# Six search rounds beside each chunk of a fused two-layer kernel's first FFN, and eight slots to a round after it

## The chip, the cores and the metric

One core of one Trainium2 chip runs the whole program. The metric is the device time of one execution in microseconds, as the median of the runs shown (three for the kernel before).

## The reference, cut to what matters

Sixteen sequences of 256 tokens with 128 features (4096 tokens, fp32) go through two layers.

```
xn = layernorm(x);  s = attention0(xn)            # 16 heads of width 8, one key/value head, full softmax
g  = silu(FFN0(xn))                               # shared expert 512 + 15 experts x 256, gelu, top 3 of 15 gates
x  = x + s * g
xn = layernorm(x)
scores = q k^T / sqrt(8), causal                  # attention 1: 16 heads
keep the 32 largest scores of each row, softmax over them, times v, times Wo, plus bo
g  = silu(FFN1(xn))                               # 8 experts x 512, silu(gate) * up, top 2 of 8
out = x + s * g
```

FFN0 computes all its experts for all tokens. FFN1 computes listed tiles of 512 tokens of one expert each. The top 32 of a row of scores in attention 1 are found on VectorE by four passes, each a MAX8 and a MATCH_REPLACE8.

## The kernel before, in words

The tokens are worked on in eight chunks of 512 (two sequences each). After a prologue (layer norm, FFN0's gates, the split of FFN0's first weights in a high and a low part), one Block holds everything, with one in-order program for each engine. All five programs walk through the same list of **frames**, made by `plan()`:

- An **F frame** holds steps of FFN0 of one chunk. Its 34 steps (tiles of 128 hidden units) are divided evenly over the chunk's F frames. A step is three fp32r products on TensorE (`up`, L799 to L801), a GELU on ScalarE (L1100), for 30 of the tiles a product with the gate on GpSimd (L1631), and a `down` product some tiles later (L808).
- An **X frame** holds steps of attention 0 of one chunk: 16 pairs of heads in two frames of eight. Scores (L886), their row maxima on VectorE (L1332), scores again turned (L898), exponentials (L1161), values (L936), output copies (L1181).
- A **G frame** comes after the last chunk. FFN1's 92 tile steps (`gate_up1`, `silu` at L1109 and L1110, `down1`) are spread over 26 of the G frames, from the seventh on. Its slots are numbered, and `SLOTS_G` says how many a frame has. The last nine frames also gather FFN1's rows for the output, a chunk per frame, on GpSimd's queue (`gather_chunk` L1732, `add_chunk` L1739, `finish_chunk` L1746 and L1748) with a SiLU on ScalarE (L1271).

Beside each frame, from the second F frame of chunk 1 on, runs one **round** of attention 1: a round is two "thirds" of a head group's causal scores (2/3 of a head group, 96 rounds in all, six per sequence, `ROUNDS`). In a round VectorE does `search` in eight pieces: piece 0 is the MAX8 of both thirds on the scores in PSUM and the scaled negative maxima (L1383, once per round), piece 1 the first MATCH_REPLACE8, pieces 2 to 7 the other passes, three for each third. `select` (L1371) then zeroes the exponentials of what was not found: the first third's after piece `SELECT_A`, the second third's after piece 7. In X frames GpSimd does the selections. The eight pieces are spread over the frame's steps, about 8/steps in each. In each frame TensorE makes the next round's scores (`scores1`, L853 and L858), turns the previous round's two thirds (`turn`, L907) and multiplies them by the values (`values1`, L922). ScalarE makes this round's exponentials (`exp1`, L1147), empties the turned thirds (`empty`, L1168) and copies outputs (L1177). At which share of a frame each of these stands is a table: `SCORES_AT`, `TURN_AT` (two thirds), `VALUES_AT`, `EXP_AT`, `QK_AT` (the projection of a head group for a later round, L955 to L956, L1197, L1202, split on GpSimd at L1769 and spread by ScalarE at L1132 `SPREAD_LAG` steps later), `V1_AT`, `O1_AT` (TensorE's turn of a sequence's outputs, read by VectorE at L1407 and L1409), `ATT1_AT`, `Y1_AT`.

The small work between two chunks is put at tile numbers of the next chunk's FFN0: turning the outputs of attention 0 (`O0_TILE`, L943), the square root of the variance (`STD_TILE`, L1252), the turned layer norm (`LN_TILE`), FFN1's router logits (`LOGITS_TILE`), its exponential one tile before `RANK_TILE` (L1255), the ranks (`RANK_TILE`, L1014 to L1021) and the weights one tile behind; then the projections of attention 0 (`Q0_TILE`, `K0_TILE`, `V0_TILE`). All these and attention 1's projections share one PSUM bank (`MI`).

GELU, exponential, SiLU and square root use different tables of ScalarE; a switch shows as ACT_TABLE_LOAD under the line of the function that needs it.

Of the kernel before, what the change touches and what calls it, by code (L numbers as in the profile page):

```python
# [57 lines left out]


F0_TILES = 16  # L60
FRAMES_F1, FRAMES_F, FRAMES_X = 4, 5, 2
SLOTS_G = 5
DOWN_LAG = 3
SPREAD_LAG = 2
FFN_FROM, FFN_FRAMES = 6, 26


SCORES_AT = dict(F=0.6, X=0.6, G=0.45)
TURN_AT = dict(F=(0.0, 0.3), X=(0.0, 0.3), G=(0.0, 0.3))
VALUES_AT = dict(F=(0.5, 0.8), X=(0.6, 0.75), G=(0.5, 0.8))  # L70

EXP_AT = dict(F=0.25, X=0.25, G=0.25)
QK_AT = dict(F=0.3, X=0.3, G=0.3)

V1_AT = (1, 0.15)
O1_AT = ((1, 0.45), (1, 0.9))
ATT1_AT, Y1_AT = (2, 0.1), (3, 0.0)

O0_TILE, STD_TILE, LN_TILE, LOGITS_TILE, RANK_TILE = (1, 3, 5, 7), 8, 10, 12, 15
Q0_TILE, K0_TILE, V0_TILE = (18, 21, 24, 25), 27, 32  # L80

SELECT_A = 6
POOL_SELECTS = "X"

PIECES_X = 5
# [41 lines left out]
def plan():  # L127
# [20 lines left out]
    first_g = len(frames)  # L148
    add("G", NCH, [list(range(SLOTS_G))] * (LAST + 1 - taken))

# [18 lines left out]
    for fr in frames:  # L169
# [6 lines left out]
        if r == V1_AT[0]:  # L176
            use(fr, fr.at(V1_AT[1]), ("v1", s))
        for q in range(2):
# [12 lines left out]
    n_steps = STEPS1 + DOWN_LAG + 2  # L191
    slot_of = [SLOTS_G * FFN_FROM + q * SLOTS_G * FFN_FRAMES // n_steps for q in range(n_steps)]
    step1 = {(first_g + u // SLOTS_G, u % SLOTS_G): q for q, u in enumerate(slot_of)}
    for j in range(LISTED):
        u = slot_of[PER_E1 * (j - 1) + 1] if j else slot_of[0] - 2
        use(g[u // SLOTS_G], u % SLOTS_G, ("x1", j))
    return frames, first_g, step1


def build(nc, A, out):  # L200
# [5 lines left out]
    with ExitStack() as ctx:  # L206
# [439 lines left out]
        for f, fr in enumerate(frames):  # L646
            if fr.kind == "X" and fr.first:
                uses += [("ffn", fr.chunk), ("m", fr.chunk, 0)]
            for k, u in enumerate(fr.steps):
# [6 lines left out]
                for m in range(2):  # L656
                    if fr.n and k == fr.at(VALUES_AT[fr.kind][m]):
                        outputs_before[1, 2 * fr.n - 2 + m] = n_out
# [79 lines left out]
        with nc.Block(no_gpsimd_drain=True) as blk:  # L738
# [49 lines left out]
            def _(pe):  # L788
# [245 lines left out]
                for f, fr in enumerate(frames):  # L1034
# [16 lines left out]
                    for k, t in enumerate(fr.steps):  # L1051
# [8 lines left out]
                        if (f, k) in step1:  # L1060
# [3 lines left out]
                            if 0 <= n1 - DOWN_LAG < STEPS1:  # L1064
                                down1(n1 - DOWN_LAG)
                        if follows is not None and k == (fr.at(SCORES_AT[fr.kind]) if fr.n is not None else len(fr.steps) - 1):
                            scores1(follows)
                        if fr.n:
                            for m in range(2):
                                if k == fr.at(TURN_AT[fr.kind][m]):  # L1070
                                    turn(2 * fr.n - 2 + m)
# [6 lines left out]
                        for m in range(2):  # L1078
                            if fr.n and k == fr.at(VALUES_AT[fr.kind][m]):
                                values1(2 * fr.n - 2 + m)  # L1080
# [11 lines left out]
            def _(act):  # L1092
# [181 lines left out]
                for f, fr in enumerate(frames):  # L1274
# [11 lines left out]
                    for k, t in enumerate(fr.steps):  # L1286
# [10 lines left out]
                        if fr.n:  # L1297
                            for m in range(2):
                                if k == fr.at(TURN_AT[fr.kind][m]):
                                    empty(2 * fr.n - 2 + m)  # L1300
                        if fr.kind == "X" and t % 2 and t >= 3:
                            output0(c, t // 2 - 1)
                        for m in range(2):
                            if fr.n and k == fr.at(VALUES_AT[fr.kind][m]):
                                output1(2 * fr.n - 2 + m)
                        later = [(name, left - 1) for name, left in later]
                        for name, left in later:
                            if left == 0:
                                spread(name[1])
                        later += [(name, SPREAD_LAG) for name in fr.has(k) if name[0] == "qk1"]  # L1310
                        for name in fr.has(k):
# [313 lines left out]
            def _(pool):  # L1625
# [146 lines left out]
                for f, fr in enumerate(frames):  # L1772
                    c = fr.chunk
                    for k, t in enumerate(fr.steps):
# [6 lines left out]
                        if fr.kind == "F":  # L1781
# [4 lines left out]
                            if c and 18 <= t < 18 + 2 * CT:  # L1786
                                tail_scatter(c - 1, t - 18)
                        if f == first_g + 3 and k == SLOTS_G - 1:
                            tail_slots(NCH - 1)
                            for n in range(2 * CT):  # L1790
                                tail_scatter(NCH - 1, n)
                        if (f, k) == (first_g + 4, SLOTS_G - 2):
                            for j in range(2):
# [97 lines left out]
```

## Time and profile before

| what | value |
|---|---|
| median of 3 runs (lowest, highest) | 2064.3 us (2060.77, 2065.52) |
| the profiled execution's own time | 2059.36 us |
| its span | 2057.6 us |
| mean granted TensorE clock | 0.885 |
| PE busy | 1606.8 us (78%) |
| DVE busy | 1487.6 us (72%) |
| ACT busy | 1348.4 us (66%) |
| POOL busy | 995.5 us (48%) |

PE, DVE, ACT and POOL are TensorE, VectorE, ScalarE and GpSimd. Busy shares are means over stages with different work, so the table of busy time by stage tells more than the page: cut at the starts of rounds, it shows which engine is full in which part. A wait for another engine costs only where the waiting engine is the one that sets the pace there.

### The profile page before, as it was taken

The numbers are of one execution on the slowest core, as the hardware profiler recorded it, in microseconds if no ns is written. First come the engines' busy times: TensorE is split into PE (matmuls) and PEld (weight loads), VectorE is DVE, ScalarE is ACT, GpSimd is POOL, SyncE is SP. The second block draws the span as 40 slices with busy tenths as digits, with TensorE's granted clock in tenths as the row PEclk, the third lists the DMA queues.
The fourth block names the chain that finished last, engine by engine and source line by source line (L and its number), as shares of the span: only waits on it lengthen the run. The fifth ranks groups of instructions, "written<-read, shape, count | busy, mean of one in ns | idle before, by whom it ended". The sixth has DMA issues, their size and how long they took to land. (4 is left out here: it accounts for less than half of the span.)

```text
span 2057.6 us, 37955 instructions
## 1 busy us (share of the span) xinstructions
PE 1606.8 (78%) x12094; PEld 1166.7 (57%) x12094; DVE 1487.6 (72%) x6699; ACT 1348.4 (66%) x2758; POOL 995.5 (48%) x897
## 2 busy tenths in 40 slices
PE   3799888988888888988988886678887878856243
PEld 3456455555555555555555554467777777744232
DVE  5124878778878768777888858968684867799654
ACT  2456768767767758667668665378886878844342
POOL 2343723723724713722723631357776777512664
PEclk9999999999999989999999998579998999955555
DMA  4232211211212201211211120112222222100111
GB/s 151 63 112 48 81 43 38 83 52 38 91 43 48 87 38 37 73 62 32 67 73 37 48 87 4 35 48 68 78 65 65 63 72 73 37 6 11 42 40 33
DMA packets 42920, 117.03 MB, mean 57 GB/s; under 512 B 7425, under 2 KB 16402, under 8 KB 41938
## 3 DMA queue, kind: packets, MB, share of 16 engines
q1 hardware_dynamic: 27312, 74.87, 11.5%
q0 software_dynamic: 12928, 38.55, 6.0%
q8 instruction: 98, 1.61, 0.3%
q10 hardware_dynamic: 2482, 1.19, 0.2%
q14 instruction: 100, 0.82, 0.1%
HBM read 102.00 MB, written 46.66 MB: 72 GB/s over the span
## 5 line engine op out<-in xcount | busy, mean ns | idle before, releaser
L1631 POOL TENSOR_TENSOR hb<-hb,gate 128x512 f32<-128x512 f32 x240 | 309.1, 1298 | 271.3 <-ACT hb L1100 270.4
L1364 DVE MATCH_REPLACE8 xr<-top,xr 128x96 f32<-128x96 f32 (+6 forms) x1344 | 402.3, 306 | 0.0
L1357 DVE MAX8 top<-xr 128x8 f32<-128x96 f32 (+6 forms) x1344 | 355.6, 310 | 8.2 <-DVE att L1409 7.0
L1332 DVE TENSOR_REDUCE mx<-ps 128x2 f32<-128x512 f32 x256 | 163.8, 686 | 168.9 <-PE ps L886 165.0
L808 PE MATMUL ps<-hb,w 128*128 128x512 f32 x544 | 282.1, 610 | 0.0
L1769 POOL TENSOR_TENSOR q<-full,high 128x256 fp32r<-128x256 f32 x64 | 47.6, 743 | 442.5 <-ACT high L1202 439.0
L907 PE MATMUL ps<-ident,e 128*128 128x128 f32 x768 | 140.7, 314 | 133.7 <-ACT pts L1168 81.2
L1100 ACT ACTIVATE hb<-ps,b 128x512 f32<-128x512 f32 x272 | 183.2, 683 | 92.2 <-PE ps L801 90.7
L1371 DVE SCALAR_TENSOR_TENSOR e<-xr,e 128x448 f32<-128x448 f32 (+1 forms) x164 | 147.6, 900 | 102.0 <-ACT e L1147 99.2
L799 PE MATMUL ps<-xhi,w1hi 128*128 128x512 f32 x272 | 174.5, 641 | 33.9 <-ACT hb L1100 26.5
L907 PEld LDWEIGHTS ps<-ident,e 128*128 128x128 f32 x768 | 104.4, 161 | 156.6 <-ACT pts L1168 90.4
L1147 ACT ACTIVATE e<-ps,nm 128x32 f32<-128x32 f32 (+7 forms) x512 | 150.2, 388 | 21.1 <-DVE xr L1364 20.1
L824 PE MATMUL ps<-w1lo,w1hi 128*128 128x256 f32 x368 | 118.3, 322 | 57.7 <-ACT hb L1110 38.5
L1168 ACT ACTIVATE pts<-ps 128x512 f32<-128x512 f32 x192 | 116.5, 607 | 67.1 <-PE ps L907 66.6
L1357 DVE MAX8 top<-ps 128x8 f32<-128x32 f32 (+7 forms) x512 | 119.3, 297 | 52.6 <-PE ps L858 47.5
L1161 ACT ACTIVATE hb<-ps 128x512 f32<-128x512 f32 x192 | 106.9, 597 | 58.0 <-PE ps L898 56.1
L898 PE MATMUL ps<-q,gate 128*128 128x256 f32 x512 | 114.2, 324 | 29.8 <-DVE mx L1332 25.4
L1364 DVE MATCH_REPLACE8 xr<-top,ps 128x96 f32<-128x96 f32 (+6 forms) x448 | 135.2, 311 | 0.1
L886 PE MATMUL ps<-gate,q 128*128 128x256 f32 x512 | 111.6, 329 | 20.4 <-DVE mx L1332 9.0
L808 PEld LDWEIGHTS ps<-hb,w 128*128 128x128 f32 x544 | 99.1, 195 | 28.9 <-issue 14.4
L1132 ACT ACTIVATE qbd<-q,group 128x256 fp32r<-128x256 f32 x256 | 108.9, 502 | 9.3 <-POOL q L1769 8.9
L858 PE MATMUL ps<-k,qbd 128*128 128x32 f32 (+7 forms) x512 | 113.5, 340 | 0.0
(252 smaller groups left out, 4153.4 us busy)
## 6 DMA issues: line engine op xcount, KB each, us to landing
gate<-gates_t SPq DMA_DIRECT2D x120, 256.0 KB, 3.2
raw<-in_w_dram SPq DMA_DIRECT2D x1, 2176.0 KB, 14.0
w<-in_w_dram SPq DMA_DIRECT2D x1, 2176.0 KB, 17.6
xall<-in_x_dram SPq DMA_DIRECT2D x4, 512.0 KB, 6.9
out_dram<-xall SPq DMA_DIRECT2D x8, 256.0 KB, 2.3
slots_x<-g,idx POOLq DMA_INDIRECT x64
w<-slots_y,slots POOLq DMA_INDIRECT x64
wq<-in_wq_dram ACTq DMA_DIRECT2D x2, 256.0 KB
```

The source lines that it names most:

```text
L799: nc.tensor.matmul(o, w1hi[:, f], xhi[:, :], start=True, stop=False)
L808: nc.tensor.matmul(ACC, w2[:, t, :], hb[:, t % HB, :], start=(t == 0), stop=False).then_inc(down_done, 1)
L824: nc.tensor.matmul(o, w_hi[j % 2][:, w], x1hi[j % 2][:, x], start=True, stop=False)
L907: last = nc.tensor.transpose(PT[:, m * P:(m + 1) * P], e1[:, n2 % 3, m * P:(m + 1) * P], ident[:, :])
L1100: nc.scalar.activation(hb[:, t % HB, :], ps[:, B_H0 + t % 2, :], ACT.Gelu, bias=b1[:, t:t + 1]).then_inc(act_done, 1)
L1147: last = nc.scalar.activation(e1[:, n2 % 3, c0:c0 + w], S1[:, m, c0:c0 + w], ACT.Exp, bias=nm1[:, m, i:i + 1], scale=SCALE)
L1168: nc.scalar.activation(pts[:, n2 % 2, :], PT, ACT.Copy).then_inc(pts_ready, 1)
L1332: nc.vector.reduce_max(mx0[:, u // 2 % 2, :, 32 * g + R_MAX], ps[:, slot_at["M", h] % 3, :].rearrange("p (q k) -> p q k", k=SEQ), AX_X).th ...
L1357: nc.vector.max(top, src).then_inc(top_found, 1)
L1364: nc.vector.match_replace(rest, top, src, TAKEN).then_inc(top_taken, 1)
L1371: nc.vector.scalar_tensor_tensor(out=e, in0=spaced(xr[:, n2 % 3, :], first, step, count, width), scalar=IS_TAKEN, in1=e, op0=ALU.is_lt, op ...
L1631: nc.gpsimd.tensor_tensor(h, h, gate[:, e % 4, :], ALU.mult).then_inc(gated, 1)
```

## The change

Only the tables that `plan()` and the five programs read are changed, and one length. F chunks from the third on have six F frames in place of five, so their steps are 5 or 6 in a frame instead of 6 or 7, and eight rounds run beside a chunk instead of seven. The number of rounds is fixed, so there are 42 G frames in place of 48. G frames have eight slots in place of five. The second third beside FFN0 is turned at six tenths of the frame in place of three, its values come at nine tenths, and the first third's values at three tenths.

```diff
-FRAMES_F1, FRAMES_F, FRAMES_X = 4, 5, 2
-SLOTS_G = 5
+FRAMES_F1, FRAMES_F, FRAMES_X = 4, 6, 2
+SLOTS_G = 8
 DOWN_LAG = 3
-SPREAD_LAG = 2
+SPREAD_LAG = 3
...
-SCORES_AT = dict(F=0.6, X=0.6, G=0.45)
-TURN_AT = dict(F=(0.0, 0.3), X=(0.0, 0.3), G=(0.0, 0.3))
-VALUES_AT = dict(F=(0.5, 0.8), X=(0.6, 0.75), G=(0.5, 0.8))
+SCORES_AT = dict(F=0.6, X=0.75, G=0.45)
+TURN_AT = dict(F=(0.0, 0.6), X=(0.0, 0.3), G=(0.0, 0.45))
+VALUES_AT = dict(F=(0.3, 0.9), X=(0.6, 0.75), G=(0.5, 0.8))
...
-QK_AT = dict(F=0.3, X=0.3, G=0.3)
-
-V1_AT = (1, 0.15)
+QK_AT = dict(F=0.3, X=0.15, G=0.3)
+
+V1_AT = (1, 0.0)
...
-O0_TILE, STD_TILE, LN_TILE, LOGITS_TILE, RANK_TILE = (1, 3, 5, 7), 8, 10, 12, 15
-Q0_TILE, K0_TILE, V0_TILE = (18, 21, 24, 25), 27, 32
-
-SELECT_A = 6
+O0_TILE, STD_TILE, LN_TILE, LOGITS_TILE, RANK_TILE = (0, 2, 4, 6), 8, 9, 12, 14
+Q0_TILE, K0_TILE, V0_TILE = (18, 20, 22, 25), 27, 31
+
+SELECT_A = 5
```

**ACT beside FFN0, around the router's exponential (`ex<-dif`, L1255), chunk 2.** Before:

```order
420 L1147 ACT_TABLE_LOAD
421 L1147 ACTIVATE e<-ps,nm 128x32
422 L1147 ACTIVATE e<-ps,nm 128x96
423 L1147 ACTIVATE e<-ps,nm 128x256
424 L1147 ACTIVATE e<-ps,nm 128x160
425 L1147 ACTIVATE e<-ps,nm 128x224
426 L1255 ACTIVATE ex<-dif 128x32
427 L1100 ACT_TABLE_LOAD
428 L1100 ACTIVATE hb<-ps,b 128x512
```

Now:

```order
444 L1147 ACTIVATE e<-ps,nm 128x256
445 L1197 ACTIVATE full<-ps,cols 128x256 x2
446 L1202 ACTIVATE high<-full,parts 128x256 x2
447 L1100 ACT_TABLE_LOAD
448 L1100 ACTIVATE hb<-ps,b 128x512
449 L1255 ACT_TABLE_LOAD
450 L1255 ACTIVATE ex<-dif 128x32
451 L1100 ACT_TABLE_LOAD
452 L1100 ACTIVATE hb<-ps,b 128x512
453 L1168 ACTIVATE pts<-ps 128x512
```

The router's exponential no longer follows the round's exponentials directly: a GELU stands between them, and the exponential has a table load of its own ahead of it and GELU's behind.

**POOL from the last product of FFN1 (`more<-hb`, L1637) to the first gather (`w<-slots_y`, L1732).** `q` and `k` (L1769) are the splits of one projection. Before:

```order
647 L1637 TENSOR_TENSOR more<-hb 128x512
648 L1769 TENSOR_TENSOR q<-full,high 128x256
649 L1769 TENSOR_TENSOR k<-full,high 128x256
650 L1702 DMA slots_y<-mx,row_of 8320x512
651 L1769 TENSOR_TENSOR q<-full,high 128x256
652 L1769 TENSOR_TENSOR k<-full,high 128x256
...
659 L1769 TENSOR_TENSOR q<-full,high 128x256
660 L1769 TENSOR_TENSOR k<-full,high 128x256
661 L1732 DMA w<-slots_y,slots 128x128 x8
```

Now:

```order
655 L1637 TENSOR_TENSOR more<-hb 128x512
656 L1769 TENSOR_TENSOR q<-full,high 128x256
657 L1769 TENSOR_TENSOR k<-full,high 128x256
658 L1702 DMA slots_y<-mx,row_of 8320x512
659 L1769 TENSOR_TENSOR q<-full,high 128x256
660 L1769 TENSOR_TENSOR k<-full,high 128x256
661 L1732 DMA w<-slots_y,slots 128x128 x8
```

Four projections less lie between the end of FFN1 and the first gather; two rounds in three have one, so these are six rounds. From the first gather on the rows are the same.

## Rows read from the trace of the kernel before

**Rows 1.** The page: busy time, and the span in 40 slices.
```profile
PE 1606.8 (78%) x12094; PEld 1166.7 (57%) x12094; DVE 1487.6 (72%) x6699; ACT 1348.4 (66%) x2758; POOL 995.5 (48%) x897
...
PEclk9999999999999989999999998579998999955555
```
**Rows 2.** Busy time by stage (columns in the first row; x is the count).
```profile
core 0: us, PE busy (x) PEld busy (x) DVE busy (x) ACT busy (x) POOL busy (x), PEclk, DMA share, GB/s
...
323.60:472.90 149.30, 132.31 (x941) 86.94 (x934) 114.54 (x501) 106.90 (x201) 69.99 (x64) 0.97 0.19 60
...
946.30:1100.30 154.00, 132.60 (x953) 86.04 (x945) 127.85 (x511) 109.55 (x209) 71.52 (x66) 0.98 0.19 58
...
1256.50:1347.60 91.10, 54.49 (x442) 41.12 (x438) 83.04 (x430) 39.93 (x96) 25.99 (x30) 0.58 0.10 32
1347.60:1807.20 459.60, 375.05 (x3546) 343.50 (x3547) 327.75 (x1569) 369.01 (x867) 311.36 (x256) 0.92 0.20 63
```
**Rows 3.** L1383, once per round: stage (c), then 1807 to 1899.5 us.
```profile
L1383 DVE TENSOR_SCALAR nm<-top x26: 170/730/1967, 1347.6 to 1789.7; 128x6 f32<-128x6 f32 x26
...
L1383 DVE TENSOR_SCALAR nm<-top x9: 171/172/173, 1807.2 to 1899.2; 128x6 f32<-128x6 f32 x9
```
**Rows 4.** Busy time by stage: eight rounds alone.
```profile
1807.20:1899.20 92.00, 56.25 (x491) 42.75 (x491) 90.20 (x478) 41.64 (x108) 14.76 (x18) 0.57 0.02 7
```
**Rows 5.** Busy time: last output copy of attention 0 to FFN0's sum; six such.
```profile
324.10:424.80 100.70, 92.08 (x549) 57.67 (x550) 74.26 (x371) 74.68 (x134) 58.80 (x53) 0.97 0.27 85
...
sum 621.40, PE 555.39 PEld 345.03 DVE 482.94 ACT 451.99 POOL 356.47; mean PE 92.57 PEld 57.51 DVE 80.49 ACT 75.33 POOL 59.41
```
**Rows 6.** Busy time: FFN0 of chunk 0, then the two parts of chunk 1's.
```profile
71.20:95.80 24.60, 24.58 (x76) 15.85 (x77) 0.00 (x0) 11.06 (x17) 14.80 (x12) 0.90 0.34 96
95.80:133.80 38.00, 38.00 (x120) 21.32 (x119) 0.00 (x0) 21.18 (x33) 29.29 (x24) 1.00 0.38 139
...
174.80:209.20 34.40, 32.24 (x142) 21.96 (x143) 11.98 (x47) 25.53 (x43) 17.97 (x16) 1.00 0.29 64
209.20:273.40 64.20, 54.64 (x307) 31.40 (x306) 55.87 (x275) 47.60 (x88) 41.80 (x39) 0.95 0.28 99
```
**Rows 7.** Busy time of one round beside FFN0, chunk 6.
```profile
985.60:999.60 14.00, 13.01 (x90) 8.48 (x89) 13.57 (x62) 9.66 (x18) 7.76 (x10) 1.00 0.21 57
```
**Rows 8.** ACT in order of time, same round: start, us, what, idle before.
```profile
986.51 1.28 ACT L1147 ACT_TABLE_LOAD   x1 [2.29 <-DVE xr L1364]
987.80 1.51 ACT L1147 ACTIVATE e<-ps,nm 128x32 f32<-128x32 f32 x5
989.17 0.25 ACT L1255 ACTIVATE ex<-dif 128x32 f32<-128x32 f32 x1
989.44 1.28 ACT L1100 ACT_TABLE_LOAD   x1
```
**Rows 9.** PE in order of time, same round.
```profile
986.18 0.30 PE L1014 MATMUL ps<-mw,before 128*128 128x32 f32 x2
...
991.48 0.50 PE L799 MATMUL ps<-xhi,w1hi 128*128 128x512 f32 x1 [0.99 <-ACT hb L1100]
```
**Rows 10.** Waits of PE and of DVE in stage (c): us, times, longest.
```profile
PE ps L824 <- ACT hb L1110: 38.5, 20, 4.4
...
PE ps L824 <- ACT more L1110: 12.1, 11, 2.7
...
DVE top L1357 <- PE ps L858: 37.3, 12, 5.8
DVE e L1371 <- ACT e L1147: 34.6, 12, 6.1
```
**Rows 11.** ACT in stage (c), by line.
```profile
L1168 ACT ACTIVATE pts<-ps 128x512 f32<-128x512 f32 x53 | 32.6, 615 | 19.2 <-PE ps L907 18.8 <-ACT w1lo L1264 0.5
```
**Rows 12.** Selections by shape: chunk 6 beside FFN0, then alone.
```profile
L1371 DVE SCALAR_TENSOR_TENSOR e<-xr,e 128x448 f32<-128x448 f32 x7 | 9.2, 1312 | 0.1
...
L1371 DVE SCALAR_TENSOR_TENSOR e<-xr,e 128x448 f32<-128x448 f32 x11 | 6.8, 620 | 0.2
```

## The prediction

> **What bounds the kernel now.** I read the page first [rows 1]. PE is the busiest engine, and its granted clock is near full until the 25th of the 40 slices, drops there, comes back, and stays at half in the last five. So the kernel has stages, and I cut the span into stages by the one VectorE instruction that each round of attention 1 has (L1383) and read busy time by stage [rows 2]. The reader is to see four regimes. (a) Chunks 2 to 7, 323.6 to 1256.5 us: PE is busy for 132.3 of 149.3 us in the first of the six and 132.6 of 154.0 in the fifth, at a granted clock of 0.97 and 0.98; DVE for 114.5 and 127.9. Seven rounds run beside each. (b) 1256.5 to 1347.6: six rounds beside the last chunk's routing. (c) 1347.6 to 1807.2: 26 rounds [rows 3] beside the second FFN, 17.7 us each, PE and ACT both near 81%. (d) From 1807.2 on: rounds alone. The eight that begin from 1807.2 up to 1899.2 [rows 3] take 92.0 us, 11.5 each, and DVE is busy for 90.2 of these 92.0 [rows 4]: there DVE is the bound, PE has a third of its time free and runs at half clock. The last eight share their time with the gathers on POOL and take longer.
>
> So the end of the kernel pays 11.5 us for a round that PE could carry earlier, if a round beside the first FFN costs less than that. The change trades six rounds: 51 instead of 45 are done before the G frames, and G has 42 frames instead of 48. All 96 rounds remain, no arithmetic and no DMA is removed.
>
> **Term 1, six rounds leave the stretch in which they run alone.** After the FFN's last frame there are 10 frames instead of 16. The queue of POOL shows it: five projections' splits between the last FFN product and the first gather became two, for six frames less. The gathers sit in the last nine frames by number counted from the end, and the same rounds (87 to 95) carry them in both kernels, so the slow rounds stay: term 1 is 6 x 11.5 = **-69.0 us**. Stages (b) and (c) keep their six and 26 frames.
>
> **Term 2, a sixth round beside each of chunks 2 to 7.** No row shows six, so I price one by differences. The stretch from the last output copy of attention 0 to the copy of the FFN's sum takes 621.4 / 6 = 103.6 us with five rounds, PE busy for 92.57 of them [rows 5]. Chunk 0 does its 34 tiles with no round in 62.6 us, 24.6 for the first 16 and 38.0 for the other 18, with PE busy throughout [rows 6]. The first 16 tiles of chunk 1, with the routing of the chunk before and two projections but no search, take 34.4 us [rows 6], 9.8 more than chunk 0's. Left for five rounds: 103.6 - 62.6 - 9.8 = 31.2, 6.2 us each. A second difference: chunk 1's other 18 tiles with four rounds take 64.2 us, 26.2 more than chunk 0's, 6.55 each, at 4.5 tiles per round (there will be 5.7, there were 6.8). The sixth round makes the stretch denser, so I take the upper, 6.5: 6 x 6.5 = **+39.0 us**. What lies beside: by the same differences PE works (92.57 - 62.58 - 32.24 + 24.58) / 5 = 4.5 us for a round, and DVE 90.2 / 8 = 11.3 us [rows 4]. PE has 11.0 and DVE 23.1 us idle in each of these stretches [rows 5], so neither span must grow by all of this work. Bounds: 0 (all in idle time), and 14.0 us, the length of a round in which DVE is busy for 13.57 [rows 7].
>
> **Term 3, the router's exponential.** It moves from tile 14 to tile 13 and so, in chunks 2 to 7, away from the round's own exponentials. Before, it used their table [rows 8]; now it has a load ahead of it and one behind, as ACT's order shows, six times: twelve loads of 1.28 us. The two loads and the 0.25 us for the exponential are 2.8 us in which no GELU is made. PE has two banks and down products meanwhile: in the stretch of rows 8, where ACT spends 4.3 us on loads and exponentials, PE waits 0.99 us [rows 9]. I take 1.0 each: **+6.0 us**, bounds 0 and 6 x 2.8 = 17. (The load's user starts 1.29 us after it, and the next load 0.02 us after the exponential ends [rows 8]. The Trainium skill, "ScalarE: Activation LUTs", section "What ACT_TABLE_LOAD costs", gives about 2.66 us for a switch with its drain. By it term 3 would be at most 6 x 5.6 = 34 us. The trace shows no such drain here, so the row decides.) Term 2 includes the two loads of a round, as its rows do.
>
> **Term 4, eight slots to a round beside the second FFN.** The same 97 steps lie on 208 slots in place of 130, still 3.7 in a frame, and DVE gets one piece of the search per slot in place of one or two. What changes is ACT's order: before, both thirds' copies, the projection and the exponentials lie between neighbouring steps; now the second copy stands two slots later, often behind another step. PE waits here for ACT's copies of the up products 38.5 + 12.1 us [rows 10]. One copy of 0.61 us [rows 11] out of the way in 26 frames is 16 us; I take half, **-8.0 us**. On the other side the first third's selection comes one piece (an eighth of 11.3 us, 1.4) earlier, where DVE already waits 12 times for the exponentials [rows 10]: 12 x 1.4 = +17 is the other bound. DVE is busy for 328 of 460 us [rows 2], which covers it unless PE's turning waits behind.
>
> **Moves that I cost at nothing.** The second third's turning at six tenths beside the FFN: ACT's empties no longer follow one another, and the next exponentials that need its buffer come a whole frame later; if the selection is late, PE waits less than now. First values at three tenths: their copy is made one slot before. Outputs of attention 0 one tile sooner: ACT's copy of the last one must end first; PE has one tile of up products ahead of it. Rank one tile sooner: PE waits for DVE's choice if DVE is behind; in rows 9 its rank products (L1014) start without a wait. Scores of a round at three quarters of an X frame: DVE finds them later; but its waits for scores, 37.3 us in stage (c) [rows 10], are not in that place. Projections one slot apart in the end: POOL's splits stay behind the gathers.
>
> **Sum.** -69.0 + 39.0 + 6.0 - 8.0 = -32.0 us. The profiled execution took 2059.4 us (span 2057.6), so it would become 2027.4; the median of the runs shown is 2064.3, 4.9 more. For the median I say **2032.0 us**.
>
> **Rivals.**
> 1. *The sixth round is nearly hidden.* For: 11.0 us of idle PE against 4.5 of work, 23.1 idle on DVE against 11.3. Against: chunk 1, denser in rounds, paid 6.55 each. At 2 us each: 2064.3 - 69 + 12 - 2 = 2005.
> 2. *Slower: DVE becomes the bound beside the first FFN.* Place: the F frames with 5 or 6 tiles. PE's and ACT's work for them is less than a search of 11.3 us plus the routing, so every F frame lasts as long as DVE's queue, and PE stands at the turning that waits for the selection. Its price is the 14.0 us of rows 7: 6 x 14.0 - 69 - 2 = +13, 2077. It decides from 12.5 us per added round. For: selections beside POOL's gating take 1312 ns, alone 620 [rows 12], and rounds of 14 us with a full DVE already exist. Against: DVE's idle time in [rows 5]. (The Trainium skill, "SBUF — State Buffer", section "Who interferes with whom", says that a VectorE instruction with two SBUF inputs contends with a GpSimd one that reads SBUF, and one of them blocks. The rows agree: all six rounds would move to where POOL works, which by this rule is 12 selections x 0.69 = 8.3 us more of DVE time, idle time so long as rival 2 does not hold.)
> 3. *Stage (c) gains far more.* The waits of PE for ACT (50.6 us) halve: -69 + 39 + 6 - 25 = -49, 2015. For: bursts on ACT end. Against: ACT is busy for 369 of 460 us itself [rows 2].
> 4. *Nothing comes out:* the alone rounds left behind grow, because the routing, the FFN and the gathers need their distance and the 10 frames left are too few. Against: after the FFN the gathers still start two frames later, some 23 us. 2064.
>
> **Chances.** Forecast 0.46, rival 1 0.12, rival 2 0.20, rival 3 0.14, rival 4 0.08. Within 0.2% (4.1 us, about what a measurement of this kernel can tell from no change) is rival 4 alone: 0.08; slower is rival 2: 0.20; faster the rest: 0.72. The range, 2008 to 2077: its low end leaves out most of rival 1, its high end half of rival 2, together about 0.2. The bounds of terms 3 and 4 (-6 to +11 and -8 to +25 about the forecast) lie inside, and so does term 2 with up to 12 us a round (+33).
>
> **What would show it.** Right: G frames start about 45 us later (1301), stretches of rows 5 last 111 us, PE busy 97 in them; 26 rounds of stage (c) in about 452 us; ten rounds behind it, in 181 us in place of 250. ACT has 74 table loads at the round's exponentials (L1147) in place of 68, and seven at the router's (L1255) in place of one. Wrong: a stretch of rows 5 over 116 us (rival 2) with DVE above 95%, or under 106 (rival 1); stage (c) away from 452 by over 16; rounds alone over 11.7 us.

## The result, and the profile after

| | before | after |
|---|---|---|
| median of the runs of this comparison (lowest, highest) | 2062.53 us (2060.47, 2065.52), 4 runs | 1974.29 us (1973.77, 1981.44), 4 runs |
| profiled execution, its span | 2059.36, 2057.6 us | 1973.77, 1971.9 us |

The ratio is 0.9579 [0.9553, 0.9605]: 88 us less, 56 more than forecast and below the range. I read the page of the kernel after first (busy time, then 40 slices):

```profile
PE 1587.0 (80%) x12094; PEld 1153.6 (58%) x12094; DVE 1480.8 (75%) x6699; ACT 1377.7 (70%) x2782; POOL 996.3 (51%) x897
...
PEclk9899999999998999998999999856899999995555
```

PE and DVE run the same number of instructions as in [rows 1], and PE is busy 20 us less with them at a mean granted clock of 0.894 in place of 0.885; the shares rose because the span shrank. The stages tell more. Busy time after, cut as [rows 2]: chunk 2, chunk 6, then stages (b), (c) and (d); columns are the stretch, its length, then PE, PEld, DVE, ACT and POOL busy, granted clock, DMA share, GB/s:

```profile
319.90:477.20 157.30, 140.26 (x1031) 91.50 (x1022) 132.36 (x568) 118.94 (x224) 71.32 (x66) 0.98 0.18 58
951.70:1114.10 162.40, 141.89 (x1001) 92.89 (x999) 129.31 (x564) 117.70 (x222) 70.52 (x65) 0.94 0.16 53
1265.50:1364.00 98.50, 56.50 (x447) 43.85 (x439) 82.78 (x431) 40.71 (x96) 25.37 (x30) 0.56 0.09 29
1364.00:1792.00 428.00, 366.62 (x3542) 334.99 (x3543) 331.95 (x1569) 367.73 (x867) 312.48 (x256) 0.94 0.21 67
1792.00:1971.90 179.90, 75.01 (x648) 55.73 (x648) 117.95 (x605) 72.65 (x151) 97.99 (x96) 0.51 0.13 36
```

| profiled, us | before | after | difference | forecast |
|---|---|---|---|---|
| chunks 2 to 7 (48 rounds in place of 42) | 932.9 | 945.6 | +12.7 | +45 (terms 2 and 3) |
| all before them | 323.6 | 319.9 | -3.7 | 0 |
| (b) six rounds | 91.1 | 98.5 | +7.4 | 0 |
| (c) 26 rounds | 459.6 | 428.0 | -31.6 | -8 (term 4) |
| (d) 16 rounds, now 10 | 250.4 | 179.9 | -70.5 | -69 (term 1) |

So the gain beyond the forecast lies in two places: a chunk grows by 2.1 us and not by 7.5, and stage (c) gave 31.6. The stretches of [rows 5], from the last output copy of attention 0 to the FFN's sum, after (the first, and the sum of six):

```profile
320.50:424.00 103.50, 94.40 (x610) 59.47 (x611) 90.65 (x432) 85.32 (x154) 60.33 (x55) 0.98 0.24 82
...
sum 637.70, PE 573.26 PEld 362.27 DVE 536.97 ACT 514.36 POOL 361.00; mean PE 95.54 PEld 60.38 DVE 89.50 ACT 85.73 POOL 60.17
```

They last 106.3 us on average against 103.6. PE does 3.0 us more, DVE 9.0, ACT 10.4, and the idle time of each falls, PE's from 11.0 to 10.7 and DVE's from 23.1 to 16.8. The added round shows as less work than the prediction said (4.5 us of PE and 11.3 of DVE). On DVE and ACT most of it found room in idle time; on PE it did not: the stretch grew by 2.7 us, and PE by 3.0.

### The profile page after: what moved, and what is told of

Same layout as the page of the kernel before. It is cut to its first block, busy times and chain, and to the rows that moved or that the text cites. A ratio compares the mean times of both kernels' runs of the same rounds, so it can differ in the third digit from the quotient of the medians.

```text
span 1971.9 us, 37979 instructions
## 1 busy us (share of the span) xinstructions
PE 1587.0 (80%) x12094; PEld 1153.6 (58%) x12094; DVE 1480.8 (75%) x6699; ACT 1377.7 (70%) x2782; POOL 996.3 (51%) x897
## 4 chain that ended last, share of the span: by engine, by line
PE 32%; DVE 23%; ACT 16%; issue 13%; POOL 12%; DMA 0%; DVEq 0%; ACTq 0%; POOLq 0%
DVE xr L1364 7%; DVE top L1357 6%; PE ps L808 5%; DVE mx L1332 4%; POOL hb L1631 3%; PE ps L936 3%; ACT e L1147 3%; PE ps L898 3%; PE ps L886 2%; POOL w L1732 2%; ACT L1147 2%; DVE e L1371 2%; PE ps L799 2%; POOL slots_x L1720 1%; PE ps L838 1%
## 5 line engine op out<-in xcount | busy, mean ns | idle before, releaser
L1769 POOL TENSOR_TENSOR q<-full,high 128x256 fp32r<-128x256 f32 x64 | 46.9, 733 | 374.8 <-ACT high L1202 369.6
L1100 ACT ACTIVATE hb<-ps,b 128x512 f32<-128x512 f32 x272 | 182.5, 683 | 64.7 <-PE ps L801 63.3
L1371 DVE SCALAR_TENSOR_TENSOR e<-xr,e 128x448 f32<-128x448 f32 (+1 forms) x164 | 144.4, 880 | 100.1 <-ACT e L1147 97.2
L1147 ACT ACTIVATE e<-ps,nm 128x32 f32<-128x32 f32 (+7 forms) x512 | 150.0, 388 | 23.0 <-DVE xr L1364 21.9
L907 PE MATMUL ps<-ident,e 128*128 128x128 f32 x768 | 135.6, 306 | 29.4 <-DVE e L1371 21.4
L886 PE MATMUL ps<-gate,q 128*128 128x256 f32 x512 | 115.4, 336 | 21.4 <-DVE mx L1332 11.8
L1756 POOL TENSOR_SCALAR xr<-xr 128x448 f32<-128x448 f32 (+1 forms) x28 | 36.5, 1302 | 168.9 <-DVE xr L1364 131.2
L922 PEld LDWEIGHTS ps<-pts,vx 128*32 128x32 f32 x3584 | 66.4, 120 | 93.0 <-issue 79.2
```

Source lines behind the costliest of these rows:

```text
L886: last = nc.tensor.matmul(o[:, q * SEQ:(q + 1) * SEQ], q0[:, j, t:t + P], kg[g][:, s * SEQ:(s + 1) * SEQ], start=True, stop=True)
L907: last = nc.tensor.transpose(PT[:, m * P:(m + 1) * P], e1[:, n2 % 3, m * P:(m + 1) * P], ident[:, :])
L1100: nc.scalar.activation(hb[:, t % HB, :], ps[:, B_H0 + t % 2, :], ACT.Gelu, bias=b1[:, t:t + 1]).then_inc(act_done, 1)
L1147: last = nc.scalar.activation(e1[:, n2 % 3, c0:c0 + w], S1[:, m, c0:c0 + w], ACT.Exp, bias=nm1[:, m, i:i + 1], scale=SCALE)
L1371: nc.vector.scalar_tensor_tensor(out=e, in0=spaced(xr[:, n2 % 3, :], first, step, count, width), scalar=IS_TAKEN, in1=e, op0=ALU.is_lt, op ...
```

## The experiments

Theory A: the two lengths do it, with any tables (a sixth round hides in idle time, eight slots free stage (c)). Theory B: the lengths give what was forecast, and the rest comes from the tables that the prediction costed at nothing. "G starts" is where the last chunk's FFN0 and attention 0 are done. Medians, and profiled stages in us; the ratio is to runs of the kernel before on the same chip, whose medians were 2059.4 to 2062.5:

| kernel | median (lowest, highest) | ratio to before [95%] | G starts | (b) | (c) | (d) | mean stretch of [rows 5] |
|---|---|---|---|---|---|---|---|
| before | 2062.5 | | 1256.5 | 91.1 | 459.6 | 250.4 | 103.6 |
| after | 1974.3 (1973.8, 1981.4) | 0.9579 [0.9553, 0.9605] | 1265.5 | 98.5 | 428.0 | 179.9 | 106.3 |
| e1 six frames alone | 2038.3 (2036.6, 2045.2) | 0.9906 [0.9873, 0.9940] | 1312.4 | 90.9 | 453.8 | 180.8 | 112.5 |
| e2 eight slots alone | 2057.1 (2048.3, 2063.2) | 0.9984 [0.9963, 1.0005] | 1256.9 | 97.6 | 447.2 | 251.6 | 104.3 |
| e3 new, five frames | 2065.7 (2052.9, 2079.7) | 1.0020 [0.9994, 1.0046] | 1298.6 | 96.9 | 431.8 | 250.5 | 111.7 |
| e4 new, five slots | 1991.5 (1989.2, 1996.2) | 0.9676 [0.9647, 0.9706] | 1265.3 | 90.8 | 453.8 | 180.1 | 106.2 |
| e6 new, old turning (F) | 1982.7 (1972.9, 1983.5) | 0.9605 [0.9576, 0.9633] | 1271.9 | 98.2 | 431.9 | 179.7 | 107.8 |
| e7 new, old turning (G) | 1981.7 (1979.0, 1982.9) | 0.9606 [0.9578, 0.9634] | 1265.9 | 96.4 | 435.8 | 181.9 | 106.4 |
| e8 new, all old tiles | 2016.3 (2012.0, 2022.0) | 0.9777 [0.9752, 0.9802] | 1310.0 | 98.5 | 431.8 | 179.9 | 112.4 |
| e9 new, old selection | 1991.0 (1989.1, 1992.5) | 0.9661 [0.9645, 0.9678] | 1273.8 | 100.1 | 435.7 | 179.0 | 108.7 |
| e10 new, old spread | 1991.7 (1987.1, 1996.2) | 0.9657 [0.9637, 0.9678] | 1280.7 | 98.8 | 435.1 | 179.7 | 107.8 |
| e11 new, old X tables | 1987.1 (1985.8, 1997.3) | 0.9656 [0.9626, 0.9687] | 1272.1 | 100.0 | 432.1 | 179.7 | 105.0 |
| e12 new, old V1 | 1973.5 (1969.9, 1982.4) | 0.9568 [0.9547, 0.9589] | 1261.9 | 98.1 | 440.8 | 179.8 | 106.4 |
| e15 new, old outputs | 2010.9 (2005.1, 2014.1) | 0.9747 [0.9713, 0.9780] | 1295.5 | 97.9 | 435.2 | 179.7 | 110.9 |
| e16 e1 + new outputs | 2038.4 (2028.3, 2047.5) | 0.9883 [0.9833, 0.9933] | 1302.5 | 90.6 | 461.3 | 181.4 | 112.5 |
| e17 e3 + old outputs | 2048.6 (2041.9, 2054.4) | 0.9939 [0.9918, 0.9960] | 1264.4 | 98.5 | 431.3 | 250.5 | 107.1 |
| e18 e16 + selection, spread | 2031.5 (2024.8, 2035.1) | 0.9838 [0.9817, 0.9858] | 1306.8 | 92.1 | 452.6 | 181.8 | 110.5 |
| e19 e18 + turning (F) | 2018.7 (2015.9, 2023.6) | 0.9795 [0.9775, 0.9814] | 1290.0 | 92.4 | 449.7 | 182.0 | 109.2 |
| e20 new, other old tiles | 1992.2 (1990.1, 1994.3) | 0.9655 [0.9638, 0.9672] | 1281.4 | 97.5 | 433.6 | 179.9 | 108.5 |
| e21 new, last tail spaced | 1969.0 (1964.6, 1973.0) | 0.9553 [0.9538, 0.9568] | 1252.6 | 99.5 | 430.8 | 179.9 | 105.4 |

A stage of one profile is worth less than a median: the F and X parts of after, e4, e7 and e21 are the same program, and G starts at 1265.3 to 1265.9 in three of them and at 1252.6 in the fourth; stage (c), where all its tables are the new ones, lasts 428 to 435 us. I read nothing into stage differences of 10 us or less unless the medians agree.

### The lengths and the tables apart

**e1**, the kernel before with one line changed:

```diff
-FRAMES_F1, FRAMES_F, FRAMES_X = 4, 5, 2
+FRAMES_F1, FRAMES_F, FRAMES_X = 4, 6, 2
```

> The kernel before with six F frames for five and nothing else. Theory A (the sixth round is cheap whatever the tables say, because PE and DVE have idle time in each chunk): some 2 us a chunk, -70.5 + 12.7 - 3, about 2004 us, G frames from 1266 us on. Theory B (the moved tiles and turnings make it cheap): the price of the differences before, 6.5 us a chunk, 2034 us, G frames from 1296 us on. Below 2015 is A, above 2025 is B.

Measured: 2038.3 us, 4 above theory B's number, so A falls for the frames. G starts 55.9 us later than before, 9.3 per chunk, and (d) is 69.6 shorter.

**e2**, the kernel before with

```diff
-SLOTS_G = 5
+SLOTS_G = 8
```

> The kernel before with SLOTS_G = 8 for 5 and nothing else. Theory A (the number of slots makes the stage beside the second FFN shorter by itself): stage (c) goes from 460 to about 430 us and the stage ahead of it grows by 7: 2062 - 24 = 2038 us. Theory B (the slots need the later turning, the earlier selection and the longer spread lag): stage (c) stays within 10 us of 460, the whole at 2055 to 2065 us.

Measured: -4 us by the medians, not told from no change in ten runs. Stage (c) is 12.4 shorter, (b) 6.5 longer: the time is theory B's, the stage 2 us beyond what B allowed.

**e3** and **e4**, the kernel after with one length put back:

```diff
-FRAMES_F1, FRAMES_F, FRAMES_X = 4, 6, 2    (e3)
+FRAMES_F1, FRAMES_F, FRAMES_X = 4, 5, 2
-SLOTS_G = 8                                (e4)
+SLOTS_G = 5
```

> The changed kernel with five F frames again. Theory A: it gives back what six frames alone gain, 58 us: about 2032 us. Theory B (with the new tables five rounds are also cheaper than before, so chunks 2 to 7 end earlier than 1256 us): it gives back more of the order of 69 - 6 x (price of the sixth round with new tables), and the F stretches of five rounds last under 100 us in place of 103.6; 2010 to 2025 us.

> The changed kernel with five slots again. Theory A (slots by themselves): stage (c) back to 455 to 465 us, the whole at 1974 + 24 = 1998 us. Theory B (the other tables of G frames carry it): stage (c) under 445 us, the whole at 1985 us or less.

e3 gave 2065.7, slower than both theories allowed: at five frames the new tables make the chunks longer (its profiled execution was its slowest, 2079.7, so its stages overstate this). e4 gave 1991.5, between its two theories (1998 and at most 1985). So with the new tables six frames are worth -91 us (e3 to after), with the old ones -23 (before to e1). At six frames the tables of the chunks are worth 47 us (e1 to e4, all of it before G starts, 1312.4 to 1265.3), and the slots 17 (e4 to after). B holds for the frames, and more: the tables help at six frames and not at five.

What the slots do stands in PE's waits in stage (c) (us in total, times, longest). e4, from 1356.1 to 1809.9 us:

```profile
PE ps L824 <- ACT hb L1110: 38.6, 19, 4.8
...
PE ps L824 <- ACT more L1110: 11.6, 9, 3.4
```

And after:

```profile
PE ps L824 <- ACT hb L1110: 16.7, 16, 2.3
...
PE ps L824 <- ACT more L1110: 6.4, 7, 1.7
```

The wait of the next tile's up product for ACT's copies falls from 50.2 to 23.1 us, 27.1 less, and (c) is 25.8 shorter. That is rival 3's mechanism at its full price. The two are not the same sum: of the 25.8 us, 20.7 are idle time of PE (453.8 - 371.7 against 428.0 - 366.6; other waits grew) and 5.1 are PE's busy time, at a granted clock of 0.94 in place of 0.92. Stage (b) gives 7.7 us back, where no FFN runs.

### One table put back at a time

Each is the kernel after with the lines of the kernel before for one table.

```diff
-TURN_AT = dict(F=(0.0, 0.6), X=(0.0, 0.3), G=(0.0, 0.45))     (e6)
+TURN_AT = dict(F=(0.0, 0.3), X=(0.0, 0.3), G=(0.0, 0.45))
-VALUES_AT = dict(F=(0.3, 0.9), X=(0.6, 0.75), G=(0.5, 0.8))
+VALUES_AT = dict(F=(0.5, 0.8), X=(0.6, 0.75), G=(0.5, 0.8))
-TURN_AT = dict(F=(0.0, 0.6), X=(0.0, 0.3), G=(0.0, 0.45))     (e7)
+TURN_AT = dict(F=(0.0, 0.6), X=(0.0, 0.3), G=(0.0, 0.3))
-O0_TILE, STD_TILE, LN_TILE, LOGITS_TILE, RANK_TILE = (0, 2, 4, 6), 8, 9, 12, 14     (e8)
+O0_TILE, STD_TILE, LN_TILE, LOGITS_TILE, RANK_TILE = (1, 3, 5, 7), 8, 10, 12, 15
-Q0_TILE, K0_TILE, V0_TILE = (18, 20, 22, 25), 27, 31
+Q0_TILE, K0_TILE, V0_TILE = (18, 21, 24, 25), 27, 32
-SELECT_A = 5     (e9)
+SELECT_A = 6
-SPREAD_LAG = 3     (e10)
+SPREAD_LAG = 2
```

> The changed kernel with the second thirds turned at three tenths and values at five and eight tenths beside FFN0, as before. Six frames with all old tables have F stretches of 112.5 us in the mean of chunks 2 to 7, with all new ones 106.3. Theory A (the turnings carry this): F stretches back above 110, 1974 + 30 = 2004 us. Theory B (the tile numbers carry it): under 108, at most 1984 us.

> The changed kernel with the second third in G frames turned at three tenths (slot 2 of 8) in place of 0.45 (slot 3). Term 4 of the prediction (moving the second copy out of the burst of exponentials and projection is what eight slots gain): stage (c) from 428 to about 440 us, 1986 us. Rival (the finer slots and the earlier selection carry it): stage (c) within 3 us of 428, 1971 to 1978 us.

> The changed kernel with the old tile numbers of the small work between chunks (outputs, layer norm, logits, ranks, projections). Theory B (they carry the cheap sixth round): F stretches back above 110, about 2004 us. Theory A (the turnings do): F stretches at most 107, and where the router's exponential has its table again 1 us less per chunk: 1968 to 1980 us.

> The changed kernel with the first third's selection after piece 6, not 5. Theory C (an earlier selection lets PE turn the first third sooner, at the frame's start): stage (c) from 428 to about 440 us and F stretches up to 2 us longer, some 1995 us. Rival (DVE waits for the exponentials longer when it selects earlier, so the later place is as good): stage (c) within 4 us of 428, 1970 to 1980 us.

> The changed kernel with SPREAD_LAG = 2. Theory D (with eight slots the old lag makes ACT wait for POOL's split, in F frames of 5 and 6 tiles too): stage (c) 5 to 15 us longer, F stretches up to 2 us longer, 1985 to 2000 us. Rival (the split is long done): 1970 to 1979 us.

Put back, each costs by the medians: turning beside FFN0 8 us, in G 7, all tiles 42, selection 17, spread 17. For the two turnings the interval overlaps that of the kernel after, so their cost is not resolved. The largest, the tiles, lies among the moves that I had put at nothing; it was 12 us more than the experiment's own number for it (2004). e7 fell between its two numbers; in it the wait of the up product for ACT's copies in stage (c) is 24.9 + 8.8 = 33.7 us, between e4's 50.2 and after's 23.1, so the later turn alone is worth about 11 of the 27 us of that wait.

```diff
-SCORES_AT = dict(F=0.6, X=0.75, G=0.45)     (e11)
+SCORES_AT = dict(F=0.6, X=0.6, G=0.45)
-QK_AT = dict(F=0.3, X=0.15, G=0.3)
+QK_AT = dict(F=0.3, X=0.3, G=0.3)
-V1_AT = (1, 0.0)     (e12)
+V1_AT = (1, 0.15)
```

> The changed kernel with SCORES_AT and QK_AT of X frames old (0.6 and 0.3). If the X tables hold the missing part: X stretches from 51.5 to 54 us or F stretches to 108 and more, 1990 us or more. If not, as the prediction costed them: within 5 us of 1974.

> The changed kernel with V1_AT = (1, 0.15), which moves the values of a sequence from slot 0 to slot 1 in G frames of eight slots and X frames, and leaves F frames of 5 and 6 steps as they are. The F stretches up to the G frames stay within 5 us; in stage (c) the values then stand next to the projection at slot 2 on the same bank: 0 to 8 us, 1974 to 1982 us.

e11 costs 13 us: its X parts last 53.8 us each from FFN0's sum to the last output copy, against 51.5. Its FFN0 stretches are 1.3 us shorter, though, so G starts only 6.6 us later; the rest of the 13 was not traced. e12 costs nothing.

### Which tiles, and how

```diff
-O0_TILE, STD_TILE, ... = (0, 2, 4, 6), 8, 9, 12, 14     (e15)
+O0_TILE, STD_TILE, ... = (1, 3, 5, 7), 8, 9, 12, 14
-O0_TILE, STD_TILE, ... = (0, 2, 4, 6), 8, 9, 12, 14     (e20)
+O0_TILE, STD_TILE, ... = (0, 2, 4, 6), 8, 10, 12, 15
-Q0_TILE, K0_TILE, V0_TILE = (18, 20, 22, 25), 27, 31
+Q0_TILE, K0_TILE, V0_TILE = (18, 21, 24, 25), 27, 32
```

> The changed kernel with the outputs of attention 0 turned at tiles 1, 3, 5 and 7 again, all else new. Theory O (the old tile numbers are dear at six frames because tile 5 is the first step of the second frame, where attention 1's values or output step (v1, y1) want the same PSUM bank in the same step, and because tile 7 leaves one tile to the variance at 8): F stretches from 106.3 back to 111 to 113 us, most of the 42 us that all old tiles cost: 2005 to 2020 us, G frames from 1295 us or later. Theory R (the rest of the tiles carries it: layer norm, ranks, projections): at most 1985 us.

> The changed kernel with the outputs at their new tiles but layer norm, ranks, router's exponential, projections and values at their old ones (10, 14, 15, 21, 24, 32). All old tiles cost 44.5 us up to the G frames, the outputs alone 30. If the two add up, these cost 14: G frames from 1280, 1988 us. If the outputs are the main thing and the rest only matters behind them: G frames within 4 us of 1265, 1978 us or less.

e15 costs 36.5 us, e20 18. By the start of the G frames that is 30.0 and 15.9, together what all old tiles cost there (44.5). In e15 the loss can be watched. Rounds 6 and 7, beside the first 11 tiles of chunk 2, take 43.1 us against 34.9 after (323.0 to 366.1, and 319.9 to 354.8); the next four take 60.7 and 60.9 us in the two kernels. Round 7 of e15 in one line (columns as above):

```profile
336.80:366.10 29.30, 21.82 (x118) 13.70 (x119) 18.76 (x86) 17.11 (x30) 9.18 (x9) 0.83 0.09 28
```

The same round after:

```profile
335.70:354.80 19.10, 16.36 (x115) 10.76 (x115) 16.94 (x84) 16.81 (x30) 8.34 (x9) 1.00 0.13 42
```

PE, DVE and ACT are busy for 74, 64 and 58% of e15's round against 86, 89 and 88%, and the clock is at 0.83. PE's timeline in e15 (start, us, line, in brackets the idle time before it and who ended it):

```profile
336.14 0.60 PE L943 MATMUL ps<-ident,ot 128*128 128x128 f32 x4
339.27 0.80 PE L962 MATMUL ps<-wv,xT 128*128 128x128 f32 x2 [2.53 <-DVEq L1414]
...
359.23 0.63 PE L943 MATMUL ps<-ident,g 128*128 128x128 f32 x4 [4.18 <-DVE g L1454]
```

ACT's and DVE's in e15:

```profile
342.27 0.38 ACT L1219 ACTIVATE vx<-ps 128x256 f32<-128x256 f32 x1 [6.06 <-PE ps L963]
...
338.49 0.25 DVE L1407 RECIPROCAL rc<-ps 128x16 f32<-128x16 f32 x1
...
349.21 0.26 DVE L1407 RECIPROCAL rc<-ps 128x16 f32<-128x16 f32 x1 [7.10 <-PE ps L943]
```

The same ones after:

```profile
336.59 0.38 ACT L1219 ACTIVATE vx<-ps 128x256 f32<-128x256 f32 x1 [1.59 <-PE ps L963]
...
339.30 0.26 DVE L1407 RECIPROCAL rc<-ps 128x16 f32<-128x16 f32 x1 [0.60 <-PE ps L943]
```

Read it as a chain. With outputs at tiles 1, 3, 5, 7 and frames of 5 or 6 tiles, the third output falls on the first step of the frame, and so does the value projection of attention 1 (L962), which wants the same PSUM bank. DVE reads an output only behind its piece of the search (L1407 at 338.49, 1.8 us after the end of PE's turn), so PE stands for 2.53 us. With outputs at 0, 2, 4, 6 the value projection has the step to itself and starts without a wait. (The Trainium skill, "Perfetto Trace Analysis", section "Matmuls", advises independent matmul groups to rotate through PSUM banks, so that one's evacuation overlaps the next one's matmuls. The row is in line with it: with one bank for both, PE stands 2.53 us until the output is read. No run here gives the two a bank each.) Behind the stop the granted clock is 0.50, the lower of its two levels (1.2 GHz), for 6.2 us in which PE is busy throughout:

```profile
339.30:345.50 6.20, 6.20 (x17) 3.51 (x21) 2.81 (x18) 2.02 (x3) 0.88 (x1) 0.50 0.03 10
```

ACT's 6.06 us in front of the copy of the values hold the stop and the slower products. DVE's 7.10 hold more than that: the fourth output is also one tile later in PE's program, behind a projection and another tile's products (2.5 us of PE, 346.04 to 348.58).

The chain is not the whole of e15. This collision happens in chunks 2 and 5 alone, the two whose second frame begins with a value projection (2.53 and 2.48 us); their stretches are 8.0 and 7.7 us longer than after's, the other four together 11.8. And round 7 has a second, longer stop: the fourth output at tile 7 is followed by the layer norm at tile 9, and PE waits 4.18 us for the normalized rows (L1454), where after (outputs end at tile 6) waits 1.91. These two stops make the 4.7 us by which PE is idle longer in this round; 5.5 more are its busy time at the lower clock. The wait for the layer norm comes in all six chunks and is the larger one. e15 (PE, chunks 2 to 7):

```profile
PE ps L943 <- DVE g L1454: 26.8, 6, 4.8
...
PE ps L962 <- DVEq L1414: 5.0, 2, 2.5
```

And after:

```profile
PE ps L943 <- DVE g L1454: 12.4, 6, 2.6
```

So e15 is not simply old outputs. It puts them two tiles ahead of a layer norm that had moved up by one, a distance that neither kernel has (before: 7 and 10, after: 6 and 9). Nor is the collision peculiar to the new length: the kernel before has it once, at 343.6 us, 2.33 us long, as its fourth output shares the second step of a frame with the value projection. Over the chunks, DVE's waits for turned outputs (320 to 1266 us), after:

```profile
DVE rc L1407 <- PE ps L943: 44.2, 24, 9.1
```

and in e15:

```profile
DVE rc L1407 <- PE ps L943: 63.5, 22, 9.2
```

To see if this is enough, the outputs' tiles were moved on the two other bases:

```diff
-O0_TILE, STD_TILE, ... = (1, 3, 5, 7), 8, 10, 12, 15     (e16, on e1)
+O0_TILE, STD_TILE, ... = (0, 2, 4, 6), 8, 10, 12, 15
-O0_TILE, STD_TILE, ... = (0, 2, 4, 6), 8, 9, 12, 14     (e17, on e3)
+O0_TILE, STD_TILE, ... = (1, 3, 5, 7), 8, 9, 12, 14
```

> The kernel before with six F frames and the outputs at tiles 0, 2, 4 and 6, all else old. Theory O: F stretches from 112.5 down to 107 to 109 us, the whole from 2038 down to 2005 to 2018 us. Theory R: within 8 us of 2038.

> The changed kernel with five F frames and the outputs at tiles 1, 3, 5 and 7. With five frames tile 6 is the first step of the second frame, tile 5 is not. Theory O: the loss of the new tables at five frames (F stretches of 111.7 against 103.6 us before) goes away, 103 to 106 us, the whole from 2066 down to 2020 to 2035 us. Theory R: within 10 us of 2066.

e17 gains 17 us over e3 by going back: at five frames it is the new tiles that fall badly (e3 has a stop of 2.71 us in front of L962 in chunk 2, e17 none). That is less than the 31 to 46 us that the collision was expected to give. e16 gains nothing over e1 in the whole, where 20 to 33 us were expected, and 10 us in G's start. So the outputs' tiles are worth 36 us only when the rest is new. DVE's waits in e1 and then in e16 show where the gain went:

```profile
DVE rc L1407 <- PE ps L943: 60.7, 25, 7.4
...
DVE pm L1479 <- PE ps L1021: 12.2, 6, 3.5
```

```profile
DVE rc L1407 <- PE ps L943: 44.4, 23, 7.4
DVE pm L1479 <- PE ps L1021: 17.0, 6, 4.2
...
DVE rstd L1451 <- ACT std L1252: 11.0, 4, 4.5
```

DVE waits 16.3 us less for the turned outputs, and 15.8 more further on in the same chain of small steps: 11.0 for ACT's square root, whose tile was not moved and for which e1 shows no wait, and 4.8 for PE's ranks. The rest was then added to e16, in two steps:

```diff
-SELECT_A = 6     (e18, on e16)
+SELECT_A = 5
-SPREAD_LAG = 2
+SPREAD_LAG = 3
-TURN_AT = dict(F=(0.0, 0.3), ...     (e19, on e18)
+TURN_AT = dict(F=(0.0, 0.6), ...
-VALUES_AT = dict(F=(0.5, 0.8), ...
+VALUES_AT = dict(F=(0.3, 0.9), ...
```

> The kernel before with six F frames, the outputs at tiles 0, 2, 4, 6, SELECT_A = 5 and SPREAD_LAG = 3; the turnings, values, other tiles and five slots are old. Theory N (the three moves need each other: each removes a wait that otherwise takes the place of the others'): G frames from 1280 us or earlier, 2000 to 2012 us. Theory T (nothing comes before the turnings are moved too): G frames from 1295 to 1303 us, 2025 to 2038 us.

> The same with the second third beside FFN0 turned at six tenths and the values at three and nine tenths. Theory N: 6 to 10 us under the run without them, as undoing them in the changed kernel cost 6.4 us up to the G frames: 1992 to 2004 us. Theory T: over 15 us under it, the whole gain of the tables appears only here.

-7 and -13 us; the first is not resolved (the intervals of e16 and e18 overlap), and neither run reached theory N's range (e18 fell in T's, e19 in neither). From e19 to e4 (the other tiles, the X tables, V1 and G's turning) it is 27 more. Added up in this order the steps are 0, 7, 13, 27; put back one by one from the kernel after they are 36.5 (outputs), 18, 17, 17, 13, 8. Some of these act in stage (c) too. By the start of the G frames alone the second set is 30.0, 15.9, 8.3, 15.2, 6.6 and 6.4, 82 in all against the 47 of all tables together.

### A version beyond

Stage (b) grew with eight slots, so e21 spaces the last chunk's small work over the eight slots:

```diff
-    for f, k, name in [(0, 0, ("o0", c, 0)), (0, 1, ("o0", c, 1)), (0, 2, ("o0", c, 2)), (0, 3, ("o0", c, 3)),
-                       (1, 1, ("std", c)), (1, 1, ("norm", c)), (1, 3, ("ln", c)), (2, 0, ("logits", c)),
-                       (2, 2, ("lexp", c)), (2, 3, ("rank", c)), (3, 0, ("weigh", c)), (3, 2, ("total",))]:
+    for f, k, name in [(0, 0, ("o0", c, 0)), (0, 2, ("o0", c, 1)), (0, 4, ("o0", c, 2)), (0, 6, ("o0", c, 3)),
+                       (1, 2, ("std", c)), (1, 2, ("norm", c)), (1, 5, ("ln", c)), (2, 0, ("logits", c)),
+                       (2, 2, ("lexp", c)), (2, 5, ("rank", c)), (3, 0, ("weigh", c)), (3, 3, ("total",))]:
```

> The changed kernel with the last chunk's small work in the first four G frames spread over eight slots as it was over five (outputs at slots 0, 2, 4, 6, the square root at 2, layer norm at 5, ranks at 5). Theory S (its slots 0 to 3 were meant for five, so at eight PE reaches the ranks before DVE has the choice): the stage ahead of the second FFN goes from 98.5 back to 91 to 93 us, 1967 to 1970 us. Rival (the eight slots themselves are finer than DVE's and PE's coupling there allows): it stays at 96 to 99 us, 1974 us.

1969.0 us; its interval and after's overlap, and stage (b), where the edit is, did not shrink (99.5 against 98.5). The time is inside theory S's range, but not by its mechanism. No gain is claimed for it.

## Why the prediction was wrong, by its own steps

**Term 1 was right.** -69.0 forecast, -70.5 measured; e1 alone -69.6, e4 -70.3. Two counts beside it are wrong and change nothing in it: 54 rounds instead of 48 are done before the G frames, not 51 instead of 45 (96 rounds less 42 and 48 G frames), and on POOL's queue six projections' splits became two, not five.

**Term 2 was too low for the old tables.** 6.5 per chunk forecast; e1, which has no table changed, shows 9.3, above the forecast and under the bound of 14. With e1's edit alone the sum would have said -30, and the medians say -23. In the kernel after, terms 2 and 3 and what the tables give together are 2.1 per chunk. Rival 1 had that number (2 us), but its reason, idle time on PE and DVE, was there in e1 too and did not hide the round.

**The step that failed is "Moves that I cost at nothing".** Together they are worth 47 us at six frames (e1 to e4). I priced each move as the wait it adds or removes at its own place, and asked what covers it. A tile number is fixed, its place in a frame is not: frames of 5 or 6 tiles shift the small steps against the steps of a round, and the forecast took term 2 from frames of the old length. That this makes the old tables a worse fit is argued, and e1, e3 and e17 agree with it: the full set of new tables gains at six frames and not at five (e3), and at five the old outputs are the better ones (e17). What is shown in rows is that the small steps of a chunk are one chain, in which a move at one place pays only if the next places move too. In e15, where I wrote "PE has one tile of up products ahead of it", PE had nothing ahead of it that it could issue in chunks 2 and 5, since its program is in order and the next thing in it was the value projection; and in all six chunks the later outputs made it wait for the layer norm. In e16 DVE's gain of 16.3 us at the outputs came back as 15.8 us at the square root and the ranks.

**Term 4 was mis-sized.** -8 forecast; the slots give -17 with the new tables (e4 to after), of which -26 in (c) and +8 in (b), and -4 without them. The mechanism is right: over half of a wait of 50 us went; I had taken half of an estimate of 16, one copy's length for each frame. The other bound, the first selection one piece earlier, did not bite (put back later, it costs 17 us, e9): DVE's waits for exponentials in stage (c) are

```profile
DVE e L1371 <- ACT e L1147: 39.9, 14, 5.8
```

against 34.6 before [rows 10], in a stage that is 31.6 shorter. The share that G's turning has in it is 7 us by the medians (e7), which is not resolved.

**Term 3 was about nothing, not 6.** Order and table loads are as forecast (seven loads at L1255, 74 at L1147). ACT after, in chunk 2:

```profile
363.46 1.28 ACT L1255 ACT_TABLE_LOAD   x1
364.75 0.23 ACT L1255 ACTIVATE ex<-dif 128x32 f32<-128x32 f32 x1
365.00 1.28 ACT L1100 ACT_TABLE_LOAD   x1
366.29 0.69 ACT L1100 ACTIVATE hb<-ps,b 128x512 f32<-128x512 f32 x1
```

PE at the same time:

```profile
363.87 0.30 PE L1014 MATMUL ps<-mw,before 128*128 128x32 f32 x2
...
366.00 0.50 PE L799 MATMUL ps<-xhi,w1hi 128*128 128x512 f32 x1
```

Its rank and down products go on, and its next up product starts at 366.00 with no wait, before the GELU. Around the five other such places of chunks 3 to 7 PE has no wait over 0.2 us either, and over chunks 2 to 7 its up products wait 7.6 us for GELUs (L1100) in place of 26.0. No run moves the exponential alone, so the term is read from these rows and not measured as a time.

**Rival 2 (DVE becomes the bound) did not come.** DVE is at 84% in the stretches of [rows 5]. The added selections beside GpSimd cost no DVE time that shows: by shape, after:

```profile
L1371 DVE SCALAR_TENSOR_TENSOR e<-xr,e 128x448 f32<-128x448 f32 x109 | 100.0, 918 | 41.1 <-ACT e L1147 39.1
L1371 DVE SCALAR_TENSOR_TENSOR e<-xr,e 128x384 f32<-128x384 f32 x55 | 44.3, 806 | 59.0 <-ACT e L1147 58.1
```

That is 144.3 us in all for the 164 of the kernel, against 147.6 before (99.9 and 47.7). The rule of the Trainium skill that stood beside this rival ("SBUF — State Buffer", section "Who interferes with whom") would have made it 8.3 us more; the sum of these rows did not rise.

**What stays open.** Why the tables fit only together is shown in two places (the outputs and the layer norm in e15, the outputs and the square root in e16), not for the whole 47 us. e8, with all small steps at their old tiles, still waits 20.1 us for the layer norm where e1, with the same tiles, waits 8.0; why was not traced. What the selection, the spread and the X tables each remove at six frames was measured as a time; of rows there are only two: in e9 PE waits 22.4 us for the copy of a query projection (L1205) where after waits 9.8, and in e10 17.5 us for the layer norm where after waits 12.4. e3's runs spread over 27 us, and no cause was found.

## What to carry to other kernels

When a length changes in a program of in-order engines, tables of places tuned for the old length can lose their fit: price the length by a row that was tuned, and then allow for what re-tuned tables may give back (here 47 of 56 us), and test them jointly, since single ones may show nothing (e16) and the same ones are worth 36 us in company (e15). Follow the small steps as one chain, and ask at each whether the next has time enough behind it. Look for two steps that want one shared bank in the same slot, with a reader that serves the bank only behind a long piece of its own. A burst on a helper engine is better priced by the wait that names it in the list of waits (here 27 of 50 us went) than by the length of the one copy that moves.

## What was not expected of the hardware

After a stall of 2.53 us PE, the busiest engine, worked for 6.2 us at a granted clock of 0.50 (1.2 GHz), and a second one of 4.18 us followed in the same round, which took 29.3 us in place of 19.1. Of these 10.2 us, 4.7 are more idle time of PE and 5.5 more busy time: the first pair of value projections (L962) takes 0.80 us where after shows 0.38. In the six stretches PE's busy time itself differs by where the small steps stand: 98.25 us on average in e1, 95.54 after, for the same 610 instructions. Of the 6.2 us per stretch between e1 and after, 2.7 are PE's slower work and 3.5 its idle time.
